# Four input rows of a state-space scan spread by TensorE and multiplied on VectorE, with new engine orders

### Which function is being tuned?

```
x = x + gnn(layernorm(x), adj)          # x (2048, 128), adj (2048, 2048), all float32
x = x + ffn(layernorm(x))               # 8 experts of hidden size 341, the best 2 per row

gnn: h = layernorm(relu(adj @ x @ gcn_w + gcn_b))
     xc, z = split(h @ w_in)            # 256 channels each
     u  = silu(causal_conv4(xc) + conv_b)
     dbc = u @ w_xp                     # 8 rank columns, 16 columns B, 16 columns C
     dt = softplus(dbc[:, :8] @ w_dt + b_dt)
     for each row t, 16 states n:  h_n = exp(dt * A_n) * h_n + dt * u * B_n;   y += h_n * C_n
     return ((y + u * D_skip) * silu(z)) @ w_out
```

### What does the change do?

The first four drives of chunk 0 go from GpSimd to VectorE. For each, TensorE spreads one row of B over 128 partitions into a PSUM bank (`OWNB`): it multiplies the 16 rows of B with one column of the identity, repeated 128 times. Each spread waits until VectorE has used the one before it. ScalarE writes the next chunk's `xps` only when the spreads of the chunk before have read it. The load of B that held these four states goes, so the B buffers are numbered by the list of the loads that are left. In the last own tile, the copies of the last state into `state`, which nothing reads later, go. The orders of all five engines are new.

```diff
@@ numbering of the B loads
-B_BEFORE = [sum(B_LOADS[:k]) for k in range(K)]
-DVE_DRIVES = []
+DVE_DRIVES = [(0, 0), (0, 1), (0, 2), (0, 3)]
+LOADS = [(k, i) for k in range(K) for i in range(B_LOADS[k])
+         if not all((k, n) in DVE_DRIVES for n in range(i * B_STATES[k], (i + 1) * B_STATES[k]))]
...
@@ SyncE, load_b
-                        kb = max(c for c in range(K) if B_BEFORE[c] <= at - B_BUFS)
-                        used = (at - B_BUFS - B_BEFORE[kb] + 1) * B_STATES[kb]
-                        sp.wait_ge(S["pool_drive"], drives_of("pool", kb, used))
-                        if drives_of("dve", kb, used):
-                            sp.wait_ge(S["dve_drive"], drives_of("dve", kb, used))
+                        kb, ib = LOADS[at - B_BUFS]
+                        sp.wait_ge(S["pool_drive"], drives_of("pool", kb, (ib + 1) * B_STATES[kb]))
...
@@ TensorE
+                elif what == "spread":
+                    at = DVE_DRIVES.index((k, i))
+                    pe.wait_ge(S["act_xps"], k + 1)
+                    if k == 0:
+                        pe.wait_ge(S["ld_cst"], 16)
+                    if at:
+                        pe.wait_ge(S["dve_drive"], at)
+                    pe.matmul(OWNB[:, 0:T], over(ident[BC0:BC0 + NS, BC0 + i:BC0 + i + 1], [NS, P]), xps[BC0:BC0 + NS, 0:T],
+                              start=True, stop=True).then_inc(S["pe_spread"], 1)
...
@@ ScalarE, xp
+                    if drives_of("dve", k, 0):
+                        act.wait_ge(S["pe_spread"], drives_of("dve", k, 0))
...
@@ VectorE, drive
-                    load, rows = b_load(k, i // B_STATES[k])
-                    dve.wait_ge(ld_b[load % B_BUFS], 16 * (load // B_BUFS + 1))
+                    dve.wait_ge(S["pe_spread"], DVE_DRIVES.index((k, i)) + 1)
...
-                                      over(rows[:, i % B_STATES[k], :].unsqueeze(1), [P, HALVES, T]), ALU.mult)\
+                                      over(OWNB[:, 0:T].unsqueeze(1), [P, HALVES, T]), ALU.mult)\
...
@@ VectorE, own.prod
-                    dve.tensor_copy(state[:, :, i * PAIR:(i + 1) * PAIR], hs[:, :, :, P - 1].rearrange("p n h -> p h n")).then_inc(S["dve_carry"], 1)
+                    if k < LAST:
+                        dve.tensor_copy(state[:, :, i * PAIR:(i + 1) * PAIR], hs[:, :, :, P - 1].rearrange("p n h -> p h n"))\
+                           .then_inc(S["dve_carry"], 1)
...
@@ orders, the parts around the first two chunks
 sp
-        load_x:0@0 load_w:1@0 load_x:1-2@0 load_adj:0-1@0 load_x:3@0 load_adj:2-3@0 load_adj:0@1 load_cst:0@0 load_adj:1-2@1
-        load_w:0@0 load_adj:3-7@1 load_adj:0-2@2 store_b:0@0 load_adj:3-4@2 load_b:0@0 load_adj:5@2 load_b:1@0
-        load_adj:6-7@2 load_b:2-3@0 load_adj:0-4@3 load_own:0@0 load_adj:5-6@3 store_b:0@1 load_b:0-3@1 load_adj:7@3
+        load_x:0@0 load_w:1@0 load_x:1-2@0 load_adj:0-1@0 load_x:3@0 load_adj:2-3@0 load_adj:0-5@1 load_cst:0@0
+        load_adj:6-7@1 load_adj:0@2 load_w:0@0 load_adj:1-7@2 load_adj:0-2@3 store_b:0@0 load_b:1-3@0 load_adj:3-5@3
+        store_b:0@1 load_b:0-1@1 load_adj:6-7@3 load_adj:0-1@4 load_b:2-4@1 load_own:0@0 load_adj:2-4@4 load_b:5@1
...
 pe
-        warm:0-2@0 conv:0@0 graph:0-15@0 graph:0@1 g:0@0 graph:1-4@1 turn:0@0 graph:5-6@1 x:0-1@0 graph:7@1 xp:0@0
-        graph:8-13@1 dt:0-1@0 graph:14-15@1 graph:0-2@2 g:0@1 graph:3-15@2 turn:0@1 g:0@2 x:0-1@1 turn:0@2 xp:0@1 graph:0@3
-        dt:0-1@1 graph:1-5@3 x:0@2 graph:6-8@3 x:1@2 own.z:0@0 graph:9-15@3 g:0@3 xp:0@2 dt:0-1@2 own.y_skip:0@0 turn:0@3
+        warm:0-2@0 conv:0@0 graph:0-15@0 graph:0-8@1 g:0@0 graph:9-13@1 turn:0@0 graph:14-15@1 graph:0-1@2 g:0@1 x:0-1@0
+        graph:2-3@2 xp:0@0 graph:4-5@2 dt:0-1@0 graph:6@2 spread:0@0 graph:7-12@2 spread:1@0 graph:13-15@2 spread:2@0
+        turn:0@1 g:0@2 spread:3@0 x:0-1@1 turn:0@2 xp:0@1 graph:0-3@3 dt:0@1 graph:4-7@3 dt:1@1 graph:8-15@3 g:0@3 x:0-1@2
+        own.z:0@0 xp:0@2 turn:0@3 dt:0-1@2 graph:0-9@4 x:0-1@3 graph:10-15@4 xp:0@3 g:0@4 dt:0-1@3 own.y_skip:0@0
...
 act
-        graph_g:0@0 graph_rows:0@0 graph_h:0@0 x:0-1@0 xp:0@0 soft:0-1@0 graph_z:0@1 decay:0-1@0 graph_g:0@1 decay:2-8@0
-        graph_rows:0@1 decay:9-14@0 graph_z:0@2 graph_h:0@1 decay:15-16@0 graph_g:0@2 decay:17-21@0 graph_rows:0@2 x:0-1@1
-        graph_h:0@2 xp:0@1 soft:0-1@1 decay:22-27@0 fade:0@1 decay:28-31@0 decay:0-6@1 x:0-1@2 own.z:0@0 decay:7-15@1
+        graph_g:0@0 graph_rows:0@0 graph_h:0@0 graph_z:0@1 x:0-1@0 graph_g:0@1 xp:0@0 graph_rows:0@1 soft:0-1@0 decay:0-3@0
+        graph_z:0@2 decay:4@0 graph_h:0@1 decay:5@0 graph_g:0@2 decay:6-8@0 graph_rows:0@2 decay:9-12@0 x:0-1@1 graph_h:0@2
+        decay:13@0 xp:0@1 decay:14-27@0 soft:0-1@1 decay:28-30@0 fade:0@1 decay:31@0 decay:0-3@1 graph_z:0@3 decay:4-8@1
...
 dve
-        norm_x:11@0 norm_x:14-15@0 graph_rows:0@0 prep:0@0 graph_norm:0@0 fold:0@0 dtu:0@0 after:0@0 dtu:1@0 after:1@0
-        sum:0-5@0 graph_rows:0@1 sum:6-7@0 graph_norm:0@1 sum:8-18@0 graph_rows:0@2 sum:19-21@0 graph_norm:0@2 dtu:0@1
+        graph_rows:0@0 prep:0@0 graph_norm:0@0 fold:0@0 graph_rows:0@1 dtu:0-1@0 after:0-1@0 drive:0-1@0 sum:0@0
+        graph_norm:0@1 sum:1@0 drive:2@0 sum:2-5@0 drive:3@0 graph_rows:0@2 sum:6-10@0 graph_norm:0@2 sum:11-27@0 dtu:0-1@1
...
 pool
-        set:0@0 drive:0-15@0 drive:0-13@1 fade:0@1 drive:14-15@1 drive:0@2 state:0@1 fade:0@2 drive:1-15@2 drive:0-2@3
-        fade:0@3 drive:3-7@3 own.rows:0@0 drive:8-15@3 drive:0@4 state:0@3 fade:0@4 drive:1-15@4 own.rows:0@1""",
+        set:0@0 drive:4-15@0 drive:0-4@1 fade:0@1 drive:5-15@1 drive:0@2 state:0@1 fade:0@2 drive:1-15@2 drive:0-5@3
+        own.rows:0@0 drive:6-8@3 fade:0@3 drive:9-15@3 drive:0@4 state:0@3 fade:0@4 drive:1-15@4 own.rows:0@1""",
```

More of the change, by code:

```diff
@@ L71 @@
     "sp": """
-        load_x:0@0 load_w:1@0 load_x:1-2@0 load_adj:0-1@0 load_x:3@0 load_adj:2-3@0 load_adj:0@1 load_cst:0@0 load_adj:1-2@1
-        load_w:0@0 load_adj:3-7@1 load_adj:0-2@2 store_b:0@0 load_adj:3-4@2 load_b:0@0 load_adj:5@2 load_b:1@0
-        load_adj:6-7@2 load_b:2-3@0 load_adj:0-4@3 load_own:0@0 load_adj:5-6@3 store_b:0@1 load_b:0-3@1 load_adj:7@3
-        load_adj:0-1@4 load_b:4@1 load_adj:2-4@4 load_b:5-6@1 load_adj:5@4 load_b:7@1 store_b:0@2 load_adj:6@4 store_c:0@0
-        load_adj:7@4 load_b:0-3@2 load_c:0@0 load_b:4-5@2 store_b:0@3 load_ffn:0@0 load_b:6-7@2 load_ffn:1-3@0 load_b:0-5@3
@@ L77 @@
-        load_ffn:4@0 load_b:6@3 store_b:0@4 load_b:7@3 store_c:0@1 load_c:0@1 load_b:0-7@4 store:0@0 store:0@1""",
-    "pe": """
-        warm:0-2@0 conv:0@0 graph:0-15@0 graph:0@1 g:0@0 graph:1-4@1 turn:0@0 graph:5-6@1 x:0-1@0 graph:7@1 xp:0@0
-        graph:8-13@1 dt:0-1@0 graph:14-15@1 graph:0-2@2 g:0@1 graph:3-15@2 turn:0@1 g:0@2 x:0-1@1 turn:0@2 xp:0@1 graph:0@3
-        dt:0-1@1 graph:1-5@3 x:0@2 graph:6-8@3 x:1@2 own.z:0@0 graph:9-15@3 g:0@3 xp:0@2 dt:0-1@2 own.y_skip:0@0 turn:0@3
[L82 to L87, removed]
+        load_x:0@0 load_w:1@0 load_x:1-2@0 load_adj:0-1@0 load_x:3@0 load_adj:2-3@0 load_adj:0-5@1 load_cst:0@0
@@ new lines @@
+        load_adj:6-7@1 load_adj:0@2 load_w:0@0 load_adj:1-7@2 load_adj:0-2@3 store_b:0@0 load_b:1-3@0 load_adj:3-5@3
+        store_b:0@1 load_b:0-1@1 load_adj:6-7@3 load_adj:0-1@4 load_b:2-4@1 load_own:0@0 load_adj:2-4@4 load_b:5@1
+        store_c:0@0 load_b:6@1 store_b:0@2 load_b:7@1 load_b:0-1@2 load_adj:5-6@4 load_c:0@0 load_adj:7@4 load_b:2-3@2
+        load_ffn:0@0 store_b:0@3 load_b:4-7@2 load_ffn:1-2@0 load_b:0-4@3 store_c:0@1 load_ffn:3-4@0 load_b:5@3 load_c:0@1
+        store_b:0@4 load_b:6-7@3 load_b:0-7@4 store:0@0 store:0@1""",
@@ new lines @@
+    "pe": """
+        warm:0-2@0 conv:0@0 graph:0-15@0 graph:0-8@1 g:0@0 graph:9-13@1 turn:0@0 graph:14-15@1 graph:0-1@2 g:0@1 x:0-1@0
+        graph:2-3@2 xp:0@0 graph:4-5@2 dt:0-1@0 graph:6@2 spread:0@0 graph:7-12@2 spread:1@0 graph:13-15@2 spread:2@0
+        turn:0@1 g:0@2 spread:3@0 x:0-1@1 turn:0@2 xp:0@1 graph:0-3@3 dt:0@1 graph:4-7@3 dt:1@1 graph:8-15@3 g:0@3 x:0-1@2
+        own.z:0@0 xp:0@2 turn:0@3 dt:0-1@2 graph:0-9@4 x:0-1@3 graph:10-15@4 xp:0@3 g:0@4 dt:0-1@3 own.y_skip:0@0
+        own.y:0-2@0 turn:0@4 own.y:3@0 x:0@4 own.y:4@0 own.z:0@1 x:1@4 own.y:5-7@0 xp:0@4 own.w_out:0@0 dt:0-1@4
+        own.x_turn:0@0 own.route:0@0 own.up1:0@0 own.up3:0@0 own.up1:1@0 own.up3:1@0 own.up1:2@0 own.up3:2@0 own.down:0@0
+        own.up1:3@0 own.up3:3@0 own.up1:4@0 own.down:1-3@0 own.y_skip:0@1 own.y:0-2@1 own.up1:5@0 own.y:3-4@1 own.up3:4-5@0
+        own.y:5-7@1 own.w_out:0@1 own.down:4-5@0 own.x_turn:0@1 own.route:0@1 own.up1:0-1@1 own.up3:0-1@1 own.up1:2@1
+        own.up3:2@1 own.up1:3-4@1 own.up3:3@1 own.down:0-1@1 own.up3:4-5@1 own.up1:5@1 own.down:2-5@1""",
@@ L93 @@
[L93 to L97, removed]
@@ L98 @@
-        decay:27-31@3 own.silu:3@0 decay:0-7@4 own.silu:4@0 decay:8-31@4 own.silu:5@0 own.x_turn:0@1 own.silu:0-2@1
-        own.route:0@1 own.silu:3-5@1 own.top_exp:0@1""",
-    "dve": """
```

(37 more changed lines are left out.)

### Where does the old version spend its time?

One profiled execution on the slowest core, in us unless ns is written; L12 is line 12 of the kernel. 1 busy time (PEld: TensorE's weight loads), 2 busy tenths in 40 slices (PEclk: granted clock), 3 DMA queues, 4 the chain that ended last, 5 costly groups with the idle time before them and its releaser, 6 DMA issues.

```text
span 247.8 us, 3115 instructions; the slowest of 8 cores (240.2 to 247.8 us)
## 1 busy us (share of the span) xinstructions
PE 195.8 (79%) x734; PEld 122.8 (50%) x734; DVE 172.7 (70%) x615; ACT 159.6 (64%) x298; POOL 154.3 (62%) x99
## 2 busy tenths in 40 slices
PE   7599999999998874999994998447965434398994
PEld 3385655554454332443453444246965321186994
DVE  2533103854483757869999974999999999995345
ACT  2522517698899967986965669989666645530540
POOL 0000002898089849999847796999999999901000
PEclk9689999999999975699998589757597955559999
DMA  5999949999289999782899723257224220000000
GB/s 112 277 300 320 300 140 268 240 284 336 70 226 282 246 303 257 141 286 79 248 260 276 288 93 127 105 148 276 87 85 157 99 85 1 0 0 5 11 3 11
DMA packets 12863, 42.33 MB, mean 171 GB/s; under 512 B 1510, under 2 KB 2102, under 8 KB 12332
## 3 DMA queue, kind: packets, MB, share of 16 engines
q1 hardware_dynamic: 12844, 42.13, 56.9%
HBM read 41.84 MB, written 0.28 MB: 170 GB/s over the span
## 4 chain that ended last, share of the span: by engine, by line
DVE 30%; PE 20%; DMA 15%; ACT 12%; issue 12%; POOL 5%; SPq 3%; POOLq 0%; ACTq 0%; DVEq 0%
DMA adj_sb<-in_adj 12%; DVE drive L734 9%; DVE HS L720 6%; PE SPARE L389 5%; DVE drive L740 5%; POOL drive L844 5%; ACT RING L591 4%; ACT L503 4%; DMA b_row<-b_rows 4%; PE SPARE L456 2%; PE HS L356 2%; SPq L314 2%; DVE prod L753 2%; PE SPARE L471 2%; DVE out_sb L818 2%
## 5 line engine op out<-in xcount | busy, mean ns | idle before, releaser
L844 POOL TENSOR_TENSOR drive<-dtu,b_row 128x768 f32<-128x768 f32 (+2 forms) x80 | 151.2, 1922 | 62.8 <-DMA b_row<-b_rows 45.2
L591 ACT ACTIVATE RING<-after,a_neg 128x512 f32<-128x512 f32 (+2 forms) x160 | 89.0, 595 | 32.1 <-DVE HS L720 24.5
L740 DVE SCALAR_TENSOR_TENSOR drive<-RING,drive 128x256 f32<-128x256 f32 (+2 forms) x96 | 49.4, 553 | 21.5 <-POOL drive L844 12.8
L356 PE MATMUL GRAPH<-adj_sb,xn 128*128 128x512 f32 (+2 forms) x128 | 49.1, 536 | 3.3 <-DMA adj_sb<-in_adj 3.3
L356 PEld LDWEIGHTS GRAPH<-adj_sb,xn 128*128 128x128 f32 x128 | 25.3, 202 | 24.5 <-issue 17.4
L389 PE MATMUL SPARE<-h_t,w_tap 128*128 128x384 f32 (+2 forms) x80 | 33.8, 579 | 2.1 <-DVE dtu L695 1.5
L734 DVE CUSTOM_DVE_ANT_0 drive<-RING,drive,faded 128x256 f32<-128x256 f32 (+1 forms) x64 | 33.0, 541 | 2.1 <-POOL faded L855 1.1
L425 PE MATMUL OWNB<-prod,consts 128*128 128x256 f32 x64 | 22.3, 492 | 15.4 <-DVE prod L753 15.4
L503 ACT ACT_TABLE_LOAD x21 | 26.9, 1283 | 10.3 <-PE SPARE L401 4.9
L720 DVE TENSOR_TENSOR_SCAN HS<-RING,state,drive 128x128 f32<-128x128 f32 x64 | 27.8, 477 | 0.1
L389 PEld LDWEIGHTS SPARE<-h_t,w_tap 128*128 128x128 f32 x80 | 16.9, 215 | 18.1 <-issue 12.3
(11 more groups left out here) (131 smaller groups left out, 208.9 us busy)
## 6 DMA issues: line engine op xcount, KB each, us to landing
adj_sb<-in_adj SPq DMA_DIRECT2D x20, 512.0 KB, 12.1
b_row<-b_rows SPq DMA_DIRECT2D x20, 512.0 KB, 4.2
adj_sb<-in_adj SPq DMA_DIRECT2D x16, 384.0 KB, 10.9
b_row<-b_rows SPq DMA_DIRECT2D x16, 384.0 KB, 5.5
w<-in_w SPq DMA_DIRECT2D x2, 1364.0 KB
c_row<-c_rows SPq DMA_DIRECT2D x2, 1024.0 KB, 6.1
xn<-in_x SPq DMA_DIRECT2D x4, 256.0 KB, 6.2
w<-in_w SPq DMA_DIRECT2D x2, 512.0 KB
```

The lines of the kernel that those rows point to most:

```text
L356: pe.matmul(GRAPH_OF[k][:, 0:T], xn[:, i, :], src[:, i % PIECE[k], :], start=(i == 0), stop=(i == JT - 1))\
L591: act.activation(RING[at % RINGS][:, 0:T], after[:, b, h, 1:T + 1], ACT.Exp, scale=a_neg[:, h, n:n + 1])\
L740: dve.scalar_tensor_tensor(mine[:, 0:W], ring[:, 0:W], 1.0, mine[:, 0:W], ALU.mult, ALU.mult, accum_out=into[:, h, n:n + 1]).then_inc(S["d ...
L844: pool.tensor_tensor(drive[:, at % DRIVES, :, 0:T], dtu[:, k % 2, :, 0:T], over(rows[:, i % B_STATES[k], :].unsqueeze(1), [P, HALVES, T]), ...
```

### How long did it take before?

| | us |
|---|---|
| time, median of 3 runs | 249.39 |
| lowest and highest run | 249.29, 252.53 |
| the profiled execution | 249.72 |
| its span on the slowest core (core 6) | 247.8 |
| spans of the 8 cores | 240.2 to 247.8 |

### What was expected?

GpSimd was taken to bound the kernel from the middle to the end of the scan; 249.4 minus 6.5 us, from an earlier second chunk, gave about 242.9 us, between 238.0 and 247.5.

### Faster or slower?

The kernel now needs 3.0% more time.

| | us |
|---|---|
| the kernel before, median of 6 runs on the same chip | 249.5 (248.31 to 252.53) |
| the changed kernel, median of 6 runs | 257.12 (255.59 to 258.1) |
| ratio | 1.0299, 95% interval 1.0243 to 1.0354 |
| span of the changed kernel on its slowest core (core 4) | 256.2 |
| spans of its 8 cores | 247.3 to 256.2 |

What follows compares the result with a forecast made beforehand.

Steps and rivals of the forecast that it cites:

- the third chunk's graph product was to end 5 to 8 us earlier: TensorE, ahead of the second chunk's transposes: with B loads behind adj, this product, which waited for adj, ends 5 to 8 us earlier.
- the second chunk's drives were to begin near 62 us instead of 68.5: GpSimd, start of the second chunk: drives begin near 62 us instead of 68.5, a gain of about 6.5 us.
- a later first chunk, paid for by the 5.1 us taken from GpSimd: Chunk 0: its projection stands behind more graph pieces and a table load; four drives fewer, 5.1 us, pay for the later start.
- the second chunk's shift was to be the result, with nothing priced behind it: Whole kernel: the second chunk's 6.5 us gain is the sum; the third chunk, where VectorE is fuller, keeps the shift.
- The way to slower that the forecast named: TensorE waits at spreads and missing adj pieces; both first chunks come some 6 us later, 255 us; slower by over 2%: 0.06.
- the widest drives keep GpSimd nearly always busy: GpSimd, middle to end of the scan: the 32 widest drives, 2,354 ns each, leave it idle for only 2.6 us.
- the state copies, and the drives themselves, bring no time: VectorE: eight copies, 1.1 us, counted as none; four added products, 2.8 us, fall where it waits; GpSimd's 5.1 us offset chunk 0.
- The tail behind the last drive: After GpSimd's last drive: an expert tail of some 35 us follows.

### Why was the prediction wrong?

- **The main cause** is the new orders from the second chunk's scan on. The spreads, VectorE's four drives, the dropped load and copies, with the orders of before, took 252.08 us beside 251.77 for the kernel before (ratio 1.0007, 0.9983 to 1.0031). With the same front and the new orders only behind it they took 258.54 beside 252.01 (1.0281, 1.0245 to 1.0316). That is nearly the whole loss of the changed kernel (257.12 beside 249.5, 1.0299).
- **Where it sits.** Those two kernels are level until the fourth chunk's first drive (141.9 and 142.2 us, means of 8 cores) and part by 2.5 us in that chunk and 2.3 behind GpSimd's last drive. In the fourth chunk the wait that the traces name is that for expert weights: SyncE's new order issues two of their loads behind a store that waits for the last chunk's projection, at 160.82 us in the changed kernel, and TensorE stands for 2.7 to 6.8 us. With only these loads moved ahead of that store, the chunk took 42.2 us in the trace instead of 44.0; the time, 256.91 us against 257.12, measured apart, does not show it. Behind the last drive VectorE ends its last product with C 5.0 us after GpSimd instead of 3.2; no run took that apart.
- **Failed step: the third chunk's graph product was to end 5 to 8 us earlier.** The second chunk's transposes, which stand behind it, came at 52.1 us instead of 50.0 (means of 8 cores). The forecast read a 12.43 us load of adj in the chain of waits as time to be won. TensorE had stood 0.52 us for it; it was busy in 43.96 of the 46 us from 20 to 66. An earlier load could give that engine no more than the 0.52, and four spreads of two matmuls took about 2.5 us more of its time.
- **Failed step: the second chunk's drives were to begin near 62 us instead of 68.5.** The inputs of these drives were ready at 73.9 instead of 68.3 (means of 8 cores). Two things held them, the late first chunk and TensorE's new order, which puts the second chunk's step sizes behind eight graph pieces of the fourth: with the step sizes alone put back they came at 73.7, with the front alone at 76.5, with both at 71.8. The 3.5 us that are left against 68.3 stand in the kernel with the old orders too (71.9), and its time shows nothing of them. The row that the forecast took for the second chunk's start, the drive at 68.46 us, is also not of that chunk: 128x512 is the form of the first chunk, whose last drive it is. It stood for a buffer that VectorE freed only after its own wait for the second chunk's step sizes; the second chunk's first drive came at 70.18:

```profile
65.27 0.56 DVE L695 TENSOR_TENSOR dtu<-SPARE,u 128x384 f32<-128x384 f32 x1 [6.70 <-ACT SPARE L573]
70.18 14.24 POOL L844 TENSOR_TENSOR drive<-dtu,b_row 128x768 f32<-128x768 f32 x8 [0.45 <-DMA b_row<-b_rows]
```

- **Mis-sized term: a later first chunk, paid for by the 5.1 us taken from GpSimd.** GpSimd's first drive came at 52.4 instead of 41.2 us (means of 8 cores), 11 us later. But this delay, large as it looks, is not enough to explain the end: with the front put back on all engines the kernel stayed at 1.0299 times the kernel before, with front and step sizes back at 1.0281.
- **Failed step: the second chunk's shift was to be the result, with nothing priced behind it.** The change gave all five engines new orders to the last instruction, and the forecast put what they do behind the front at nothing. Inputs of the second chunk at 71.8 us (front and step sizes back) or 73.9 (changed kernel) led to the same first drive of the fourth chunk, 142.2 and 142.0. Larger delays were kept: inputs at 78.6 us with the new orders alone, 81.8 with the transfers' front alone put back and 94.9 with the compute engines' led to 147.0, 150.4 and 162.2, and to 265.48, 268.42 and 278.52 us.
- **Near by luck.** The way to slower that the forecast named ended at 255 us, close to what was measured. But it was to come from TensorE standing at the spreads and at missing adj pieces, and on the slowest core TensorE stood for neither from 20 to 66 us: it was idle for 0.57 us there.
- **Right:** that the widest drives keep GpSimd nearly always busy, with 2.6 us idle before and 6.2 after; and that the state copies, and the drives themselves, bring no time, as far as the change with the old orders shows it for all of them together. The tail behind the last drive was put at some 35 us; it is 29.9 in the trace (mean of 8 cores), and the sum did not use it.
- **Open:** what else in the later orders costs time, and how much of the 5.1 us in mean span between the two kernels with the same front the weights make: 1.8 us by the fourth chunk of two traces, with no timed interval. No run took the new front with the old orders behind it, so it is not shown that this front costs nothing by itself.

### What carries over to other kernels?

When a change brings both a mechanism and new orders, run each without the other before explaining the sum; here the mechanism was worth nothing in the old orders (1.0007) and some 8 us in the new ones (265.48 us without it, 257.12 with it, measured apart), and neither figure was in the profile. The largest delay that two traces show need not be the cause: follow a few milestones to the end, and see where two kernels that are alike so far part. In the chain of waits a step's length is how long the transfer took; what it cost there is the idle time beside the engine's next entry, 0.52 us here for a load of 12.43.

### What did the runs show that was not expected?

Putting back the front of some engines alone made the kernel slower still: 278.52 us with that of the three compute engines, 268.42 with that of the transfers, against 257.12 with all new. In this kernel an engine runs through a fixed list and waits at its first unready entry, and everything behind it waits too: with the compute engines' front alone put back, a store of B whose rows were ready at about 44 us was issued at 57.22, behind loads of adj.
